# Depthwise stage of a recurrent-convolution kernel: 64x64 matmuls on one copy of y, or 128x32 matmuls on four shifted copies

## What was changed

`y` is held in four copies, one in each quadrant of 32 partitions, each shifted by one more pair of rows, so that a matmul over all 128 partitions covers four row pairs of input. A channel then takes two matmuls of 128 rows by 32 columns in place of seven of 64x64 (two channels' halves at a time); four neighbouring channels go to the four column groups of the array. The partitions of a quadrant are ordered by (x, row parity). VectorE turns each pair of rows during the recurrence; SyncE and GpSimd issue the DMAs that copy them to the other three quadrants, and GpSimd copies the home quadrant itself. The last pair is turned straight into `y`, and SyncE and ScalarE issue its copies. The weights' table is laid out anew: each of eight loads writes 16 partitions, every second one of a quadrant, in runs of 64 floats (224 before), four issued by SyncE and four by GpSimd. The second half of the first-layer weights is loaded in two parts, the batch-norm values move from GpSimd's queue to ScalarE's, the matmuls on zeros before the depthwise stage go from 14 to 2, and VectorE alone empties the sums, a PSUM bank at a time.

```diff
-CPQ = C // QUADS
+HOMES = C // 32
+RP = H // 2
+REACH = 3
+CALLS = 2
+SLOTS = RP + REACH
+NG = C // QUADS
+PER_HOME = NG // HOMES
 K = 13
-HALVES = 2
-NG = CPQ // HALVES
-SETS = 4
-STORES = ((0, 2), (2, 4), (4, 6), (6, 8), (8, 10), (10, 11), (11, 12))
-REACH = K // 4
-SHIFTS = (0, -1, 1, -2, 2, -3, 3)
-PITCH = K + 1
-TABLE = TROWS * PITCH
-WINDOW = H * PITCH
-ABOVE = H - 1 - K // 2
+TAPS = K + 4
+SPAN = 2 * W
+WORDS = 2 * CALLS
+PHASE = 2 * SPAN * WORDS
+TABLE = QUADS * PHASE
+RUN = W * WORDS
+ABOVE = W - 1 - K // 2
+BIAS_ROW = 6
+COPIED = ((0, 2), (2, 4), (4, 6), (6, 7))
+SENT = 4, 5
+ORDER = ((0, 0), (0, 1), (1, 0), (0, 2), (1, 1), (1, 2))
+BANK = 4
+EVACUATED = ((0, 4), (4, 8), (8, 12), (12, 16), (16, 20), (20, 22), (22, 24))
...
-        y_rows = sb("y_rows", [128, STREAMS, XH, BS, 2, H])
-
-        y = sb("y", [128, 32, STREAMS, XH, BS])
+        y_rows = [sb(f"y_rows{s}", [C, BS, W, 2]) for s in range(STREAMS)]
+
+        turned = sb("turned", [C, RP - 1, 32, STREAMS, BS])
+
+        y = sb("y", [128, SLOTS, C, STREAMS, BS])
...
-        parted = sb("parted", [C, 2, TROWS, 2, HALF])
-
-        toep = sb("toep", [128, CPQ, 2, WINDOW])
-        o_rows = sb("o_rows", [128, NG, HALVES, ROW])
+        folded = sb("folded", [C, K, TAPS])
+
+        parted = sb("parted", [C, QUADS, 2, SPAN, 2, CALLS])
+
+        toep = sb("toep", [128, C, RUN])
+        o_rows = sb("o_rows", [128, NG, PIX])
...
-        p_out = (p_dw[0], p_hT[0]), (p_dw[1], p_gates[0]), (p_gates[1], p_hT[1]), (p_skip[0], p_skip[1])
+        p_out = p_dw[0], p_dw[1], p_gates[0], p_hT[0], p_gates[1], p_hT[1]
...
+        def load_toep(eng, quads, loaded):
+
+            eng.wait_ge(table_stored, 16 * (2 * HOMES - 1))
+            for quad in quads:
+                for rp in range(2):
+                    eng.dma_start(toep[32 * quad + rp:32 * (quad + 1):2], bass.AP(
+                        table.tensor, (QUADS - 1 - quad) * PHASE + rp * SPAN * WORDS,
+                        [[WORDS, W], [TABLE, C], [1, RUN]])).then_inc(loaded, 16)
+
+        def copy_rows(eng, lo, hi, quads, copied):
+
+            for s in range(STREAMS):
+                eng.wait_ge(row_turned[s], hi)
+            for home in range(HOMES):
+                for quad in quads:
+                    k = (quad - home) % QUADS
+                    if k == 0:
+                        continue
+                    eng.dma_start(
+                        y[32 * quad:32 * (quad + 1), lo + k:hi + k, 32 * home:32 * (home + 1)].rearrange(
+                            "p r c s b -> p r (c s b)"),
+                        turned[32 * home:32 * (home + 1), lo:hi].rearrange("p r c s b -> p r (c s b)")).then_inc(
+                        copied, 16)
+
+        def copy_last(eng, home, shifts):
+
+            eng.wait_ge(last_turned[home], STREAMS)
+            for k in shifts:
+                quad = (home + k) % QUADS
+                eng.dma_start(
+                    y[32 * quad:32 * (quad + 1), RP - 1 + k, 32 * home:32 * (home + 1)].rearrange(
+                        "p c s b -> p (c s b)"),
+                    y[32 * home:32 * (home + 1), RP - 1, 32 * home:32 * (home + 1)].rearrange(
+                        "p c s b -> p (c s b)")).then_inc(last_copied[home], 16)
...
-            sp.dma_start(wg[:, 1:, :], w_gates[:, 1:, :]).then_inc(gates_loaded, 16)
+            sp.dma_start(wg[:, 1, :], w_gates[:, 1, :]).then_inc(left_loaded, 16)
...
-            sp.wait_ge(folded_ready, 2)
-            sp.dma_start(table, parted[:, :, :, :, :].rearrange("c x r o e -> c (x r o e)")).then_inc(table_stored, 16)
-            sp.wait_ge(table_stored, 16)
-            for q in range(QUADS):
-                for xp in range(2):
-                    p = 32 * q + H * xp
-                    sp.dma_start(toep[p:p + H, :, q % 2], bass.AP(
-                        table.tensor, (2 * q * CPQ + xp) * TABLE,
-                        [[PITCH, H], [2 * TABLE, CPQ], [1, WINDOW]])).then_inc(toep_loaded, 16)
-
-            for lo, hi in STORES:
-                sp.wait_ge(act_evacuated, hi)
-                sp.wait_ge(dve_evacuated, hi)
+            sp.wait_ge(folded_ready, 4 * CALLS)
+            for home in range(HOMES):
+                rows = slice(32 * home, 32 * (home + 1))
+                for lo, hi, to in ((home, QUADS, 0), (0, home, QUADS - home)):
+                    if hi > lo:
+                        sp.dma_start(table[rows, to * PHASE:(to + hi - lo) * PHASE],
+                                     parted[rows, lo:hi].rearrange("c k r j o a -> c (k r j o a)")).then_inc(
+                            table_stored, 16)
+
+            load_toep(sp, (0, 1), toep_loaded[0])
+            sp.wait_ge(y_padded, 2)
+            for lo, hi in COPIED:
+                copy_rows(sp, lo, hi, (0, 1), y_copied[0])
+            copy_last(sp, 0, (1, 2))
+            copy_last(sp, 2, (1, 2, 3))
+
+            for n, (lo, hi) in enumerate(EVACUATED):
+                sp.wait_ge(evacuated, n + 1)
                 sp.dma_start(out[:, lo:hi].rearrange("p g n -> p (g n)"),
-                             o_rows[:, lo:hi].rearrange("p g h n -> p (g h n)")).then_inc(stored, 16)
-            sp.wait_ge(stored, 16 * len(STORES))
+                             o_rows[:, lo:hi].rearrange("p g n -> p (g n)")).then_inc(stored, 16)
+            sp.wait_ge(stored, 16 * len(EVACUATED))
...
-            pool.dma_start(bnv[:, :, :], bn).then_inc(bn_loaded, 16)
...
-            for xp in range(2):
-                nc.gpsimd.tensor_copy(
-                    parted[:, xp, ABOVE:ABOVE + K].rearrange("c r o e -> c r e o"),
-                    folded[:, :, xp:xp + PITCH].rearrange("c r (e o) -> c r e o", o=2)).then_inc(folded_ready, 1)
-
-
-            pool.wait_ge(folded_ready, 2)
-            for q in range(QUADS):
-                if q:
-                    pool.wait_ge(toep_padded, q)
-                pool.memset(toep[32 * q:32 * (q + 1), :, 1 - q % 2], 0.0).then_inc(toep_padded, 1)
+            for rpo in range(2):
+                for a in range(CALLS):
+                    for rp in range(2):
+                        at = 1 + rp - rpo + 2 * QUADS * a
+                        nc.gpsimd.tensor_copy(
+                            parted[:, :, rp, ABOVE:ABOVE + K, rpo, a],
+                            folded[:, :, at:at + 2 * QUADS - 1:2].rearrange("c x k -> c k x")).then_inc(
+                            folded_ready, 1)
+            for n, lo in enumerate((0, RP)):
+                pool.memset(y[:, lo:lo + REACH], 0.0).then_inc(y_padded, 1)
+                if n == 0:
+                    load_toep(pool, (2, 3), toep_loaded[1])
+            pool.wait_ge(y_padded, 2)
+            for lo, hi in COPIED:
+                copy_rows(pool, lo, hi, (2, 3), y_copied[1])
+                for home in range(HOMES):
+                    rows = slice(32 * home, 32 * (home + 1))
+                    nc.gpsimd.tensor_copy(
+                        y[rows, lo:hi, rows].rearrange("p r c s b -> p r (c s b)"),
+                        turned[rows, lo:hi].rearrange("p r c s b -> p r (c s b)")).then_inc(y_kept, 1)
...
+            act.dma_start(bnv[:, :, :], bn).then_inc(bn_loaded, 16)
             act.dma_start(mi[:, :], mask_in).then_inc(mask_loaded, 16)
-            act.wait_ge(var_ready, 1)
-            nc.scalar.activation(root[:, :], var_eps[:, :], ACT.Sqrt).then_inc(root_ready, 1)
+            act.dma_start(wg[:, 2, :], w_gates[:, 2, :]).then_inc(right_loaded, 16)
+            act.wait_ge(eps_set, 1)
+            act.wait_ge(bn_loaded, 16)
+            nc.scalar.activation(root[:, :], bnv[:, 3, :], ACT.Sqrt, bias=eps[:, :]).then_inc(root_ready, 1)
...
+            nc.scalar.copy(bias_g[:, :], p_dw[1][:, 0:NG]).then_inc(bias_ready, 1)
+            copy_last(act, 0, (3,))
+            copy_last(act, 1, (1, 2, 3))
...
+                    y_rows[s][:, :, :, t % 2].rearrange("c b x -> c x b"),
+                    p_skip[s][0:C, 0:PIX].rearrange("c (x b) -> c x b", b=BS),
+                    xa[0:C, t, s].rearrange("c (x b) -> c x b", b=BS), ALU.add).then_inc(y_ready[s], 1)
+
+            def turn(s, r):
+
+                dve.wait_ge(y_ready[s], 2 * r + 2)
+                nc.vector.transpose(turned[:, r, :, s].rearrange("p c b -> p b c"),
+                                    y_rows[s][:, :, :, :].rearrange("p b x r -> p b (x r)")).then_inc(
+                    row_turned[s], 1)
+
+            def turn_last(s):
 
                 dve.wait_ge(y_ready[s], H)
-                nc.vector.transpose(y[:, :, s].rearrange("p i x b -> p (x b) i"),
-                                    y_rows[:, s].rearrange("p x b q t -> p (x b) (q t)")).then_inc(y_turned, 1)
+                for home in range(HOMES):
+                    rows = slice(32 * home, 32 * (home + 1))
+                    nc.vector.transpose(y[rows, RP - 1, rows, s].rearrange("p c b -> p b c"),
+                                        y_rows[s][rows].rearrange("p b x r -> p b (x r)")).then_inc(
```

(141 more changed lines are left out.)

33 lines of the change are left out of this document (5 added, 28 removed).

## What the kernel has to compute

```python
# x: (B=16, C=96, H=16, W=16)
# L0: a row-by-row recurrence (FEAT=48), then a skip connection
h = shuffle(conv_1x3(x, w_i2s * mask_i2s))
for row in h_rows:                         # 16 rows, each needs the one above
    s = conv1d_3(hid, w_s2s) + row
    o, f, i, g = split(sigmoid(s), 4)
    c = f * c + i * g
    hid = o * tanh(c)
y = x + conv_1x1(out_h, w_skip * mask_skip) + b_skip
# L1: seven depthwise convolutions of y, each with its batch norm, summed
out = bn0(dwconv(y, w_lk 13x13))
for w, d in ((5x5,1), (7x7,1), (7x7,2), (3x3,3), (3x3,4), (3x3,5)):
    out = out + bn(dwconv(y, w, dilation=d))
```

## Baseline

| what | value |
|---|---|
| median of 3 runs | 92.17 us (92.09 to 98.08) |
| the profiled execution's own time | 92.25 us |
| its span in the trace | 90.4 us |
| TensorE matmuls busy | 82.8 us (92%), 1024 instructions |
| VectorE busy | 45.6 us (50%) |
| ScalarE busy | 41.2 us (46%) |
| GpSimd busy | 29.1 us (32%) |
| moved by DMA | 8.73 MB, 97 GB/s on the mean |

### One profiled run, no edit

How to read it: one execution, slowest core, us unless ns; L and a number is a source line. 1 busy time by engine, 2 the same in 40 slices (tenths; PEclk the granted TensorE clock), 3 DMA queues, 4 the chain that set the end, 5 groups by cost and what they waited for, 6 DMA issues and landing times.

```text
span 90.4 us, 2470 instructions
## 1 busy us (share of the span) xinstructions
PE 82.8 (92%) x1024; PEld 70.8 (78%) x1024; DVE 45.6 (50%) x157; ACT 41.2 (46%) x143; POOL 29.1 (32%) x37
## 2 busy tenths in 40 slices
PE   4973999989999999999999999979969999999980
PEld 3652897778787887878888787768849999999970
DVE  4125147686566565665747566599981113122120
ACT  4064447567575775757667575720001113122120
POOL 5958779999999940000000000000000000000000
PEclk9999579999999999999999999999999999999999
DMA  1899999818999999999400000000000033033041
GB/s 29 245 278 228 282 232 330 216 45 134 111 106 121 128 123 103 115 123 127 47 0 0 0 0 0 0 0 7 0 0 0 7 116 116 7 123 123 6 171 62
DMA packets 6074, 8.73 MB, mean 97 GB/s; under 512 B 544, under 2 KB 4656, under 8 KB 5872
## 3 DMA queue, kind: packets, MB, share of 16 engines
q1 hardware_dynamic: 5728, 8.11, 50.1%
q0 software_dynamic: 192, 0.37, 1.7%
q10 hardware_dynamic: 144, 0.10, 0.3%
HBM read 6.66 MB, written 1.92 MB: 95 GB/s over the span
## 4 chain that ended last, share of the span: by engine, by line
PE 73%; DVE 13%; DMA 4%; ACT 4%; issue 2%; DVEq 0%; POOLq 0%
PE p_gates L389 13%; PE p_gates L385 10%; PE p_gates L392 10%; DVE y L352 8%; PE p_skip L404 7%; PE p_hT L398 7%; PE p_dw L467 6%; PE p_gates L467 6%; PE p_skip L467 6%; PE p_hT L467 5%; DMA bnv<-in_bn 4%; PE p_hT L399 4%; ACT L260 1%; DVE bias_of L370 1%; DVE h L338 1%
## 5 line engine op out<-in xcount | busy, mean ns | idle before, releaser
L251 POOL MEMSET toep<- 32x5376 f32 x4 | 18.3, 4572 | 0.2
L328 DVE TENSOR_TENSOR prod<-cell 128x96 f32<-128x96 f32 x32 | 8.5, 267 | 18.0 <-ACT cell L265 18.0
L389 PE MATMUL p_gates<-wg,hT 112*128 112x192 f32 x60 | 17.3, 371 | 0.0
L265 ACT ACTIVATE cell<-p_gates 128x192 f32<-128x192 f32 x32 | 10.5, 329 | 14.4 <-PE p_gates L392 14.4
L385 PE MATMUL p_gates<-wg,xa 128*128 128x192 f32 x64 | 16.7, 347 | 0.0
L392 PE MATMUL p_gates<-wg,xr 112*128 112x192 f32 x64 | 15.9, 333 | 0.6 <-DMA wg<-in_w_gates 0.6
L404 PE MATMUL p_skip<-hT,wk 112*128 112x128 f32 x64 | 12.8, 282 | 0.3 <-ACT hT L275 0.2
L392 PEld LDWEIGHTS p_gates<-wg,xr 112*128 112x128 f32 x64 | 11.3, 193 | 1.1 <-DMA xr<-in_x_r 1.1
L398 PE MATMUL p_hT<-ident,h 128*112 128x128 f32 x32 | 10.2, 320 | 2.0 <-DVE h L338 2.0
L344 DVE TENSOR_TENSOR y_rows<-p_skip,xa 128x128 f32<-128x128 f32 x32 | 11.9, 372 | 0.0
L389 PEld LDWEIGHTS p_gates<-wg,hT 112*128 112x128 f32 x60 | 9.5, 197 | 3.1 <-ACT hT L275 0.3
(11 more groups left out here) (57 smaller groups left out, 93.6 us busy)
## 6 DMA issues: line engine op xcount, KB each, us to landing
toep<-table SPq DMA_DIRECT2D x8, 336.0 KB, 15.1
out<-o_rows SPq DMA_DIRECT2D x5, 256.0 KB, 2.1
xa<-in_x_a SPq DMA_DIRECT2D x1, 1024.0 KB, 11.2
xa<-in_x_a SPq DMA_DIRECT2D x1, 512.0 KB, 6.7
xr<-in_x_r SPq DMA_DIRECT2D x1, 512.0 KB, 12.2
table<-parted SPq DMA_DIRECT2D x1, 336.0 KB, 5.5
xa<-in_x_a SPq DMA_DIRECT2D x2, 128.0 KB, 3.1
xa<-in_x_a SPq DMA_DIRECT2D x1, 256.0 KB, 5.0
```

The source lines that it names most:

```text
L251: pool.memset(toep[32 * q:32 * (q + 1), :, 1 - q % 2], 0.0).then_inc(toep_padded, 1)
L265: nc.scalar.activation(cell[s][:, FEAT:], p_gates[s][:, 0:GATES], ACT.Sigmoid).then_inc(acted[s], 1)
L328: nc.vector.tensor_tensor(prod[s][:, :], cell[s][:, 2 * FEAT:4 * FEAT], cell[s][:, 0:2 * FEAT], ALU.mult).then_inc(multiplied[s], 1)
L389: nc.tensor.matmul(p_gates[s][:, 0:GATES], hT[s][:, :], wg[0:KH, 1, :], start=False, stop=False)
```

## Expected

One chain was taken to set the end: recurrence, turning of y, depthwise stage, last evacuation and store. From 92.2 us, minus 8.7 (stage), minus 3.5 (earlier start), plus 1 (tail) gave 81, 8 times in 10 between 77.5 and 88.5.

## Timing with the edit

The kernel now needs 11.6% less time.

The changed kernel takes 82.16 us (median of four, 81.0 to 82.77), the kernel before 92.16 us. The ratio of the fast executions alone (81.0 and 81.82 us of the changed kernel) is 0.884, 95% interval 0.873 to 0.894. The profiled execution is the fastest of the four, 81.0 us, with a span of 79.2 us in place of 90.4.

The account below looks back on a forecast made before the run.

Parts of the forecast that it names:

- The stage shrinks to 384 records at 30 ns, about 11.5 us: Depthwise stage on TensorE: 384 records in place of 672, 30 ns each whatever the width, 20.2 to about 11.5 us, 8.7 gained.
- Four column groups overlap as four 64x64 tiles do: Depthwise stage on TensorE: condition for the 8.7 us gain, that four column groups overlap as four 64x64 tiles do now.
- The stage starts near 64 us, 3.5 us earlier: Start of the depthwise stage: most of two 3.7 us transposes leaves the path after the recurrence; start near 64, 3.5 us earlier.
- the turning of the earlier rows into VectorE's gaps: VectorE during the recurrence: most transposing moves into its gaps, the last pair costs 1.5 us per stream; alone, start near 62.7.
- late copies of y: Before the depthwise stage: last copies of earlier rows are issued only after row 14; start near 64 instead of 62.7 us.
- The tail gets a microsecond longer: After the depthwise stage: VectorE empties two double-width pieces before a 2.2 us store, adding about 1 us.
- The strongest way to a slower kernel: Table load: if 256-byte pieces take as long as large ones, 26 us become 103, stage starts near 122, kernel ends near 139.

## Afterwards

### Why the forecast of 81 us held, and which of its steps did not

The kernel went from 92.16 to 82.16 us, inside the forecast of 77.5 to 88.5. The main cause is the depthwise stage: 384 matmul records, two matmuls of two records for each of the 96 channels, where there were 672 (a 64x64 matmul serves two channels at once, so seven for each pair). The stage takes 10.7 us where it took 20.2, which is 9.5 of the 11.2 us between the two profiled spans. That the pace comes from the four column groups taking turns is shown by a run that sent four matmuls in a row to the same group: the same 384 records then took 23.3 us, and the kernel 95.59 us in its one execution, more than before the change.

- *The stage shrinks to 384 records at 30 ns, about 11.5 us.* The direction and the mechanism held; the price was mis-sized, because 30 ns was taken as a record's price whatever its width. In the kernel before this was so: 28.7 ns from one record to the next on the mean, at 80, 96 and 112 columns alike. With 128x32 matmuls, 32 records of 128 columns took 0.87 us and 32 of 112 columns 0.77 us: 27.2 and 24.0 ns, nearly in the ratio of their columns (0.885 against 0.875).
- *Four column groups overlap as four 64x64 tiles do.* Overlap of column groups is there, but the run with one group at a time shows a factor of 2.2 (59 against 27 ns), not 4; why a record then costs 59 ns stays open. The Trainium skill, on the page TensorEngine Tiling (Array Packing), section Tiling Modes, lists 128×32 as four tiles and says that tiles run weight loads and matmuls in parallel; the trace agrees that the work of different groups overlaps, as 27 against 59 ns show.
- *The stage starts near 64 us, 3.5 us earlier.* This step failed in its parts: the stage started at 65.47, 2.2 us earlier. The forecast moved the turning of the earlier rows into VectorE's gaps, which held: with GpSimd's copies made by DMAs, the half-steps with these transposes kept their 1.6 us. It set the start 3.4 us after the last h, where 3.66 were measured, and added 1.3 us for late copies of y, which TensorE did not wait for: its wait before the stage ended with VectorE's turning. What GpSimd's copies do to VectorE was put at nothing. The recurrence lost 4.6 us between its eighth and its last half-step, 4.4 of them because VectorE's operations with two SBUF inputs waited for GpSimd's copies (cell 0.92 us in place of 0.21). With memsets in place of the copies the kernel took 77.99 us, so the copies cost 3.1 us of the end by the profiled executions and 4.2 by the medians. The Trainium skill, on the page SBUF — State Buffer, section Who interferes with whom, says that a VectorE instruction with two SBUF inputs contends with a GpSimd instruction that reads SBUF and not with one that only writes it; the trace agrees on both halves, with 0.92 us beside copies and 0.21 us beside memsets.
- *Nothing was counted for the head.* The recurrence stood 2.06 us ahead by its eighth half-step, which hid nearly half of that loss. Of this, 1.4 us arise between the first and the eighth h (11.55 us in place of 12.97), and a second profile of the changed kernel has them too (11.70). A run without the two matmuls on zeros that the change adds after the first row took 13.39 us there, with TensorE at half the pace up to 14 us. The other 0.64 us, there by the first h, were luck: the second profile of the same kernel has its first h at 8.59 us, later than the kernel before at 8.12.
- *The tail gets a microsecond longer.* It was 0.5 us longer (3.0 in place of 2.5).
- *The strongest way to a slower kernel: small pieces of the table as dear as large ones, a stage that starts near 122 us.* This did not happen, and the load was never what the stage waited for. Between 22 and 27 us, with only table loads in flight, the trace holds packets of 256 bytes on SyncE's queue, 21.5 ns each on the mean, and packets of 4096 bytes on GpSimd's, 368 ns each or 23 for 256 bytes. In the kernel before, from 34 to 46 us, a packet of 896 bytes took 141 ns. Whether the new spread over partitions, the second queue or the length of a piece made the difference was not tried.

That the profiled execution took 81.0 us, the very sum of the forecast, is in part luck: the stage gained 0.8 us more than forecast, the tail cost 0.5 less, and the start was 1.3 us short. Behind the start stand an unforeseen loss of 4.6 us, an unforeseen gain of 2.06 us, and 1.3 us set aside for copies that were not waited for. The median lies 1.2 us higher; in the second profile, of an execution of 83.04 us, the first h came 1.11 us later. The total was well placed, the start of the stage was not understood.

### What to carry to other kernels

Before giving idle GpSimd a copy, see what VectorE does at that time: operations with two SBUF inputs pay for every copy that reads SBUF, and on a recurrence each of those waits is on the path. Where one wait is removed, price what the cure adds: the same copies as DMAs freed VectorE and brought a DMA wait of 4.00 us, after which TensorE ran at half clock from 64 to 70 us. Where a profile's clock column reads 1.00 near the start, compare the times of equal matmuls, as the column also reads so where the trace has no entry. And when narrow matmuls are meant to overlap, put neighbours into different column groups: the order alone was worth a factor of 2.2.

### What the runs showed of the hardware that was not expected

- A copy of GpSimd holds up VectorE selectively: operations with two SBUF inputs went from 0.21 to 0.92 us, one with a PSUM and an SBUF input stayed at 0.36 to 0.37, block transposes at 0.61. A memset held up none of these, but a tensor_scalar from SBUF to SBUF, 0.23 us in the changed kernel, took 5.45 us beside a memset of 10.36 us and ended with it; beside a shorter memset it took 1.08 us, and a prod operation waited behind it.
- A wait of 4.00 us with almost no matmuls was followed by a granted clock of 0.50 (1.2 GHz) from 64 to 70 us; the stage took 13.0 us in place of 10.7.
- The granted clock was also 0.50 for 3.4 us at the start of the stage in two other runs, the one with four matmuls in a row to a group (67.92 to 71.33 us) and the one without the two matmuls on zeros after the first row (68.63 to 72.04 us), though TensorE waited no longer there (1.50 us) than in the two profiles of the changed kernel, where it stayed full. In the second of these the same stage took 11.8 us in place of 10.7.
- The pace of the first gate matmuls differs between executions of the same kernel. The four records of the first row's first product took 0.89 us in one profile of the changed kernel and 1.62 us in the other, and the trace's first entry of the full clock comes at 4.61 and at 9.83 us. Their eighth h lay 1.26 us apart.
